# First loads split, first projection by halves of the context, and first casts dealt out anew, in a one-core attention and mixture kernel

### What is the reference?

```python
# x (4, 512, 512), ctx (4, 512, 256); Wq, Wk (128, 256), bq, bk (128); W_* (512, 512), W_gate (8, 512)
query = ctx @ Wq.T + bq
key = ctx @ Wk.T + bk
attention = softmax(query @ key.T)               # (4, 512, 512)
x = x + layernorm(x) @ attention.T
y = layernorm(x)
rw = softmax(top_k(y @ W_gate.T, 2).values)
x = x + relu(y @ W_up.T) @ W_down.T + sum(rw) * (y @ W_expert)
```

### What was edited?

- Loads: the weights of q and k are issued first; the context of batch 0 and the transposed x of batch 0 come in two halves each.
- First projection: it goes context half by context half. The first 128 columns of q have a PSUM bank of their own, and the cast of the other 384 columns no longer waits for the low part of the first 128.
- Casts: the second half of context 0 and the first half of context 1 are cast by ScalarE; VectorE casts the other halves, and its cast of the second half of transposed x comes after the second row maximum and not before it.
- TensorE's order: the first energies go ahead of the second projection; the four matmuls on zeros after the first transpose go, and the rest of the second projection is there instead; the mix of batch 0 takes attention tiles 0 and 1 for x tiles 0 and 1, then columns 0 to 255 for x tiles 2 and 3.
- Batch 0, later: the gates of tiles 0 and 1 stand between the experts of tiles 1 and 2; `y_low(0, 2)` precedes the first row maximum of batch 1, and `norm(0, 3)` precedes its first exponential.

```diff
@@ -114,6 +114,7 @@
+        ctx0b_in, xT0b_in = sem("ctx0b_in"), sem("xT0b_in")
...
@@ -125,10 +126,12 @@
+        ctx0a_hi_ready, ctx0b_hi_ready, ctx1_hi_ready = (
+            sem("ctx0a_hi_ready"), sem("ctx0b_hi_ready"), sem("ctx1_hi_ready"))
-        proj_ready = sem("proj_ready")
+        proj0_ready, proj_ready = sem("proj0_ready"), sem("proj_ready")
...
@@ -178,6 +182,8 @@
+        first_parts = ((1, slice(0, L), proj_bank(0, 1)), (0, slice(0, P), big[3]), (0, slice(P, L), proj_bank(0, 0)))
@@ -210,8 +216,7 @@
-                if b >= 1:
-                    sp.wait_ge(xT_split, b * 2)
+                sp.wait_ge(xT_split, b * 2)
@@ -234,10 +239,13 @@
                         sp.wait_ge(out_ready, b * LT + t + h + 1)
                         sp.dma_start(out[b, :, t, cols], base[:, t, cols]).then_inc(out_stored[t], 16)
-            load_ctx(0)
             sp.dma_start(wqkb[:], WqkbT).then_inc(wqk_in, 16)
+            sp.dma_start(ctx_sb[0][:, 0, :], ctxT[0][:, 0, :]).then_inc(ctx_in[0], 16)
+            sp.dma_start(ctx_sb[0][:, 1, :], ctxT[0][:, 1, :]).then_inc(ctx0b_in, 16)
             load_ctx(1)
-            load_xT(0)
+            sp.dma_start(xT_sb[:, halves[0], :], xT[0][:, halves[0], :]).then_inc(xT_in, 16)
+            sp.dma_start(xT_sb[:, halves[1], :], xT[0][:, halves[1], :]).then_inc(xT0b_in, 16)
             load_x(0)
             sp.dma_start(wexpg[:], Wexpg).then_inc(wexp_in, 16)
             sp.dma_start(wup[:], WupT).then_inc(wup_in, 16)
@@ -277,17 +285,17 @@
                             lambda c: hi[:, c, :], lambda c: lo[:, c, :], CT).then_inc(proj_ready, 1)
             def project_second_high():
-                pe.wait_ge(ctx_hi_ready, 2)
+                pe.wait_ge(ctx1_hi_ready, 2)
                 for i in range(2):
                     for c in range(CT):
                         pe.matmul(proj_bank(1, i)[:], wqk_hi[:, c, i, :], ctx_hi[1][:, c, :], start=(c == 0), stop=False)
+                        pe.matmul(proj_bank(1, i)[:], wqk_lo[:, c, i, :], ctx_hi[1][:, c, :], start=False, stop=False)
             def project_second_low():
                 pe.wait_ge(ctx_split, 2 * CT)
                 for i in range(2):
                     for c in range(CT):
-                        pe.matmul(proj_bank(1, i)[:], wqk_hi[:, c, i, :], ctx_lo[1][:, c, :], start=False, stop=False)
-                        mm = pe.matmul(proj_bank(1, i)[:], wqk_lo[:, c, i, :], ctx_hi[1][:, c, :],
+                        mm = pe.matmul(proj_bank(1, i)[:], wqk_hi[:, c, i, :], ctx_lo[1][:, c, :],
                                        start=False, stop=(c == CT - 1))
                     mm.then_inc(proj_ready, 1)
@@ -305,21 +313,29 @@
             def project_first():
-                pe.wait_ge(ctx_hi_ready, 1)
+                def hi_hi(c):
+                    for i, cols, to in first_parts:
+                        pe.matmul(to[:, cols], wqk_hi[:, c, i, :], ctx_hi[0][:, c, cols], start=(c == 0), stop=False)
+                def lo_hi(c):
+                    for i, cols, to in first_parts:
+                        pe.matmul(to[:, cols], wqk_lo[:, c, i, :], ctx_hi[0][:, c, cols], start=False, stop=False)
+                pe.wait_ge(ctx0a_hi_ready, 1)
                 pe.wait_ge(wqk_hi_ready, 1)
-                for i in (1, 0):
-                    for c in range(CT):
-                        pe.matmul(proj_bank(0, i)[:], wqk_hi[:, c, i, :], ctx_hi[0][:, c, :], start=(c == 0), stop=False)
+                hi_hi(0)
                 pe.wait_ge(wqk_split, 1)
-                for i in (1, 0):
-                    for c in range(CT):
-                        pe.matmul(proj_bank(0, i)[:], wqk_lo[:, c, i, :], ctx_hi[0][:, c, :], start=False, stop=False)
+                lo_hi(0)
+                pe.wait_ge(ctx0b_hi_ready, 1)
+                hi_hi(1)
+                lo_hi(1)
+                pe.wait_ge(ctx_split, 1)
+                for i, cols, to in first_parts:
+                    pe.matmul(to[:, cols], wqk_hi[:, 0, i, :], ctx_lo[0][:, 0, cols], start=False, stop=False)
                 pe.wait_ge(ctx_split, CT)
-                for i in (1, 0):
-                    for c in range(CT):
-                        mm = pe.matmul(proj_bank(0, i)[:], wqk_hi[:, c, i, :], ctx_lo[0][:, c, :],
-                                       start=False, stop=(c == CT - 1))
-                    mm.then_inc(proj_ready, 1)
+                for i, cols, to in first_parts:
+                    pe.matmul(to[:, cols], wqk_hi[:, 1, i, :], ctx_lo[0][:, 1, cols],
+                              start=False, stop=True).then_inc(proj0_ready, 1)
             def energies_first():
                 def high_part(m):
@@ -391,13 +407,14 @@
                     product(low(t)[:], lambda k: yT[:, k, rows], lambda k: yT[:, KT + k, rows],
                             lambda k: wexp_hi[:, k, :], lambda k: wexp_lo[:, k, :], KT).then_inc(expert_ready, 1)
-            def gates(b):
+            def gates(b, tiles):
                 if b == 0:
                     pe.wait_ge(wgate_split, 1)
                 pe.wait_ge(x2_ready, b * LT + LT)
-                pe.wait_ge(yT_in[LT - 1], times_sent(b, LT - 1) * 16)
-                for t in range(LT):
+                if tiles[-1] == LT - 1:
+                    pe.wait_ge(yT_in[LT - 1], times_sent(b, LT - 1) * 16)
+                for t in tiles:
                     rows = slice(t * P, t * P + P)
                     g = gate_bank[:, t * 2 * E:(t + 1) * 2 * E]
                     for k in range(KT):
@@ -439,45 +457,48 @@
             pe.wait_ge(zeros_ready, 1)
             keep_warm(high(0), 10)
             project_first()
+            energies_first()
             project_second_high()
-            energies_first()
-            project_second_low()
             pe.wait_ge(constants_ready, 2)
             turn_first(0)
-            keep_warm(low(0), 4)
+            project_second_low()
             pe.wait_ge(xT_hi_ready, 1)
             pe.wait_ge(xT0_hi_ready, 1)
-            pe.wait_ge(turned_hi_ready, 1)
-            for t in range(2):
-                for k in range(KT):
-                    pe.matmul(low(t)[:, 0:P], xT_hi[:, k, t * P:(t + 1) * P], attnT[:, k, 0:P], start=(k == 0), stop=False)
-            pe.wait_ge(turned_split, 1)
-            for t in range(2):
-                for k in range(KT):
-                    pe.matmul(low(t)[:, 0:P], xT_hi[:, k, t * P:(t + 1) * P], attnT[:, KT + k, 0:P], start=False, stop=False)
-            turn_first(1)
+            for m in range(2):
+                cols = slice(m * P, (m + 1) * P)
+                pe.wait_ge(turned_hi_ready, m + 1)
+                for t in range(2):
+                    for k in range(KT):
+                        pe.matmul(low(t)[:, cols], xT_hi[:, k, t * P:(t + 1) * P], attnT[:, k, cols],
+                                  start=(m == 0 and k == 0), stop=False)
+                pe.wait_ge(turned_split, m + 1)
+                for t in range(2):
+                    for k in range(KT):
+                        pe.matmul(low(t)[:, cols], xT_hi[:, k, t * P:(t + 1) * P], attnT[:, KT + k, cols],
+                                  start=False, stop=False)
+                if m == 0:
+                    turn_first(1)
             pe.wait_ge(xT_split, 2)
             for t in range(2):
                 for k in range(KT):
-                    pe.matmul(low(t)[:, 0:P], xT_lo[:, k, t * P:(t + 1) * P], attnT[:, k, 0:P], start=False, stop=(k == KT - 1))
+                    pe.matmul(low(t)[:, 0:2 * P], xT_lo[:, k, t * P:(t + 1) * P], attnT[:, k, 0:2 * P],
+                              start=False, stop=(k == KT - 1))
+            turn_first(2)
             for t in range(2, LT):
                 pe.wait_ge(exp_ready, t + 1)
-                mix_product(t, slice(0, P))
-            turn_first(2)
-            pe.wait_ge(turned_split, 2)
-            for t in range(LT):
-                mix_product(t, slice(P, 2 * P))
-                if t == 0:
-                    turn_first(3)
+                mix_product(t, slice(0, 2 * P))
+            turn_first(3)
             mix_first((0, 1, 2, 3))
             turn_y_first(0)
             energies(1, (0, 1, 2))
             turn_y_first(1)
             energies(1, (3,))
-            expert(0, (0, 1, 2))
-            gates(0)
+            expert(0, (0, 1))
+            gates(0, (0, 1))
+            expert(0, (2,))
+            gates(0, (2, 3))
             up(0)
             expert(0, (3,))
             down(0, (0, 1, 2, 3))
@@ -506,7 +527,11 @@
         def _(act):
             def ctx_high(b):
                 act.wait_ge(ctx_in[b % 2], 16 * (b // 2 + 1))
-                act.wait_ge(proj_ready, (b - 1) * 2)
+                if b == 2:
+                    act.wait_ge(proj0_ready, 3)
+                else:
+                    act.wait_ge(proj_ready, (b - 2) * 2)
                 nc.scalar.copy(ctx_hi[b % 2][:], ctx_sb[b % 2][:]).then_inc(ctx_hi_ready, 1)
             def xT_high(b, hs):
```

(64 more changed lines are left out.)

### Where does the old version spend its time?

How to read it: one execution, slowest core, us unless ns; L and a number is a source line. 1 busy time by engine, 2 the same in 40 slices (tenths; PEclk the granted TensorE clock), 3 DMA queues, 4 the chain that set the end, 5 groups by cost and what they waited for, 6 DMA issues and landing times.

```text
span 206.6 us, 3063 instructions
## 1 busy us (share of the span) xinstructions
PE 199.9 (97%) x1138; PEld 98.0 (47%) x1138; DVE 132.4 (64%) x303; ACT 88.9 (43%) x150; POOL 62.4 (30%) x66
## 2 busy tenths in 40 slices
PE   7988999999999999999999999999999999999994
PEld 2327984354444444454444444454444444544443
DVE  2695999989932588676842478875863693036322
ACT  3349967779600253847700072856600541044000
POOL 1279596918860122000680021000460321000000
PEclk9999999999999999999999999999999999999999
DMA  5997400599172122599053113398002059300022
GB/s 193 378 427 276 205 2 3 105 320 164 26 254 102 51 54 51 105 302 206 2 201 149 57 37 68 69 266 174 5 0 102 0 103 103 103 0 0 3 102 102
DMA packets 32223, 25.12 MB, mean 122 GB/s; under 512 B 27984, under 2 KB 28240, under 8 KB 30800
## 3 DMA queue, kind: packets, MB, share of 16 engines
q1 hardware_dynamic: 32208, 24.93, 43.3%
HBM read 13.91 MB, written 4.19 MB: 88 GB/s over the span
## 4 chain that ended last, share of the span: by engine, by line
PE 83%; DVE 11%; ACT 2%; DMA 2%; issue 1%; ACTq 0%; DVEq 0%
PE big L266 26%; PE big L268 26%; PE big L267 26%; PE big L437 2%; DMA yT<-y_hl 2%; DVE stats L749 1%; DVE x L746 1%; DVE attnT L714 1%; DVE row_max L695 1%; DVE stats L727 1%; DVE xT_hi L834 1%; PE big L404 1%; DVE qk_lo L682 1%; PE big L406 1%; ACT qk_hi L525 1%; DVE yT L766 1%
## 5 line engine op out<-in xcount | busy, mean ns | idle before, releaser
L563 ACT ACTIVATE x<-x,neg_mean 128x512 f32<-128x512 f32 x16 | 11.5, 719 | 54.0 <-DVE neg_mean L755 54.0
L927 POOL TENSOR_TENSOR xT_lo<-xT_sb,xT_hi 128x1024 f16<-128x1024 f32 x8 | 16.9, 2131 | 37.9 <-ACT xT_hi L517 37.2
L939 POOL TENSOR_TENSOR rstd<-var,minus_half 128x1 f32<-128x1 f32 x16 | 10.7, 668 | 53.8 <-DVE neg_mean L755 53.8
L266 PE MATMUL big<-attnT,xT_hi 128*128 128x512 f16 (+2 forms) x88 | 26.7, 316 | 0.0
L267 PE MATMUL big<-attnT,xT_hi 128*128 128x512 f16 (+2 forms) x88 | 26.7, 316 | 0.0
L268 PE MATMUL big<-attnT,xT_lo 128*128 128x512 f16 (+2 forms) x88 | 26.7, 316 | 0.0
L816 DVE SCALAR_TENSOR_TENSOR base<-big,base 128x512 f32<-128x512 f32 (+1 forms) x17 | 11.2, 660 | 24.2 <-PE big L268 24.2
L267 PE MATMUL big<-wdown_lo,hT_hi 128*128 128x512 f16 (+1 forms) x68 | 24.9, 366 | 0.0
L268 PE MATMUL big<-wdown_hi,hT_lo 128*128 128x512 f16 (+1 forms) x68 | 24.9, 366 | 0.0
L266 PE MATMUL big<-wdown_hi,hT_hi 128*128 128x512 f16 (+1 forms) x68 | 24.9, 366 | 0.0
L266 PE MATMUL big<-wexp_hi,yT 128*128 128x512 f16 x64 | 24.3, 379 | 0.4 <-DMA yT<-y_hl 0.4
(11 more groups left out here) (128 smaller groups left out, 341.2 us busy)
## 6 DMA issues: line engine op xcount, KB each, us to landing
xT_sb<-in_xT SPq DMA_DIRECT2D x4, 1024.0 KB, 4.9
x_sb<-in_x SPq DMA_DIRECT2D x4, 1024.0 KB, 5.7
out<-base SPq DMA_DIRECT2D x15, 256.0 KB, 2.4
ctx_sb<-in_ctxT SPq DMA_DIRECT2D x4, 512.0 KB, 6.4
wexpg<-in_Wexpg SPq DMA_DIRECT2D x1, 1040.0 KB, 12.5
wup<-in_WupT SPq DMA_DIRECT2D x1, 1024.0 KB, 14.4
wdown<-in_WdownT SPq DMA_DIRECT2D x1, 1024.0 KB, 8.2
wqkb<-in_WqkbT SPq DMA_DIRECT2D x1, 257.0 KB, 3.6
```

The source lines that it names most:

```text
L266: pe.matmul(bank_out, lhs_hi(k), rhs_hi(k), start=(k == 0), stop=False)
L563: nc.scalar.activation(x2[:, t, :], x2[:, t, :], ACT.Identity, bias=neg_mean2[:, b, t:t + 1]).then_inc(x2_centred, 1)
L927: nc.gpsimd.tensor_tensor(xT_lo[:, half, :], xT_sb[:, half, :], xT_hi[:, half, :], ALU.subtract).then_inc(xT_split, 1)
L939: nc.gpsimd.tensor_tensor(rstd2[:, b, t:t + 1], var2[:, b, t:t + 1], minus_half[:, 0:1], ALU.pow).then_inc(rstd2_ready, 1)
```

### What were the times without the change?

| | |
|---|---|
| time, median of 3 runs | 208.55 us (208.49 to 208.72) |
| the profiled execution's own time | 208.41 us |
| its span in the profile | 206.6 us |
| PE (TensorE matmul) busy | 199.9 us, 97% of the span |
| DVE (VectorE) busy | 132.4 us, 64% |
| ACT (ScalarE) busy | 88.9 us, 43% |
| POOL (GpSimd) busy | 62.4 us, 30% |
| HBM read, written | 13.91 MB, 4.19 MB |

### What was expected?

The prediction took one latency chain up to about 17 us, VectorE to 36 us and TensorE from 40 us as limits; 0.3 + 0.39 less some 0.1 gave 0.6 us saved: 207.9 us, range 207.1 to 208.6.

### Did it help?

Change in run time: +1.0%.

The changed kernel takes 210.60 us (median of 6 runs, 210.04 to 211.28) against 208.56 us of the kernel before beside it: ratio 1.0101, 95% interval 1.0082 to 1.0121. It is slower by about 2.0 us by the medians and 2.1 us by the ratio, which is worked out from the single runs; faster by 0.6 us was predicted. Its runs spread over 1.2 us, those of the kernel before beside it over 0.3 us.

What follows compares the result with a forecast made beforehand.

Steps and rivals of the forecast that it cites:

- TensorE is busy without a break from 40 us on: TensorE from 40 us on: full, so what is saved ahead of that point stays saved to the end, and no more.
- The earlier loads bring next to nothing: Start of the kernel: earlier loads gain almost nothing by themselves, as ten matmuls on zeros hold TensorE until 5.6 us.
- The cast of transposed x leaves the chain: 2.25 us cast between first two row maxima moved back; first attention transpose near 14.2 us instead of 16.13.
- Most of the lead is given back: Batch 1's low parts of q and k (25.05 us) and first residual (26.28 us) come only about 0.3 us earlier.
- Tighter dependence: The four attention transposes, high parts on ScalarE and low parts on VectorE follow more closely; no separate size given.
- VectorE limits up to 36 us: From about 17 to 36 us VectorE's pieces follow without a gap; after the first residual its chain is unchanged.
- The gates fill the 0.39 us wait for y tile 2: At 39.64 us TensorE's wait for transposed y tile 2 is filled by gates of tiles 0 and 1: 0.39 us saved.
- less 0.1 us for tile 3: Y tile 3's low part stands behind three maxima instead of two, costing some 0.1 us.
- strongest way to the other side: Late y tile 3 and low parts of W_up stall TensorE over 1 us before up product; kernel about 209.1 us.

### Why was the prediction wrong?

The changed kernel is slower because of the order in which TensorE now runs the first mix, with the order on ScalarE that goes with it (the high part of attention tile 1 ahead of the fourth exponential). The two were only ever changed together. With these two orders put back the time was 208.55 us, ratio 1.0002 (0.9992 to 1.0013) to the kernel before; with them alone put into the kernel before it was 212.17 us, ratio 1.0172. In the changed kernel and in that last one TensorE waits 0.7 us for the high part and 0.8 us for the low part of attention tile 1, and 1.4 us for the last tile's low part: 2.9 us. From the first attention transpose to the first residual the kernel before takes 10.15 us, the changed kernel 13.36 and the kernel before with the new order 13.39. The rest of the change comes out even: with the order put back the profiled span is 0.2 us shorter on average than in the kernel before, and 0.3 us more of the time lies outside the span. That 0.3 us came with every kernel that has the new loads; what causes it was not tested.

1. *TensorE is busy without a break from 40 us on, so what is won or lost ahead of that stays.* Right, in the wrong direction: the first residual came 1.58 us later (27.86 against 26.28 us), and 60 to 100 us was full as before. Of the rest, 0.3 us lies outside the span, and the profiled run has a wait of 0.46 us for one transposed y tile of the third batch. With the old order put back the profile has no such wait, with the last transpose moved it has 0.2 us; whether it comes by chance or from the shift wasn't settled.

2. *The earlier loads bring next to nothing, because ten matmuls on zeros hold TensorE until 5.6 us.* Right on the gain, but a cost was missed. The second half of the context, issued third, landed at about 6.0 us, where the whole context had landed at 4.1 us, and the zeros ended before it: TensorE's first matmul of the projection started at 4.93 us, and it then stood still for 0.6 us. That is not the rule: in the other five profiles of kernels with these loads the projection started at 5.4 us, and one of them has such a wait, of 0.4 us. In the six profiles the cast that waits for that half began between 5.58 and 6.39 us. The wider spread of the changed kernel's times, 1.2 us against 0.3 us beside it, may come from this; no run isolated it.

3. *The cast of transposed x leaves the chain, and the first transpose starts near 14.2 us.* Right: 14.50 us, against 16.13. The first normalization came 2.2 us earlier (13.10 against 15.27 us), as forecast; the first exponential only 0.1 us (12.02 against 12.15), as it had never stood behind the cast. The cast itself took 1.18 us instead of 2.34.

4. *Most of the lead is given back, and the low parts of q and k and the first residual come 0.3 us earlier.* This step failed, in its size and so in its sign. The lead of 1.6 us became a lag of 1.6 us: 3.2 us were given back where the forecast had 1.6 (a lead of 1.9, of which 0.3 was to stay). "Tighter dependence" was named and never priced against TensorE's queue; the forecast took VectorE for the limit from 17 us on, with its pieces one behind another. In the kernel before that is nearly so from 20 us on. In the changed kernel VectorE itself is idle for 1.60 us ahead of the reciprocal and the low part of tile 1, for 0.87 us ahead of that of tile 2 and for 1.77 us ahead of that of tile 3: the limit is now the way of each tile from TensorE through ScalarE and VectorE back to TensorE.

   Tile 1 now stands directly behind its own transpose, so TensorE stands still while ScalarE (0.60 us) and VectorE (0.69 us) work on it. Before, tile 0's products for x tiles 2 and 3 lay in between. VectorE's order adds the 0.8 us: ScalarE's high part of tile 1 was moved ahead of the fourth exponential, but VectorE kept the reciprocal that waits for this exponential ahead of its low part of tile 1. With VectorE's two pieces exchanged that wait of TensorE was gone, and the way from the first transpose to the first residual 0.74 us shorter. The Trainium skill, in "PSUM — Partial Sum Buffer", section "Engine vs sequencer instructions", says that the queues of ScalarE, VectorE and GpSimd are strictly first in, first out; the trace agrees, with the high part done at 18.2 us, the reciprocal at 18.92 us and only then the low part, at 19.00 us.

   The last transpose went behind all of the products of x tiles 2 and 3, and its own way, 0.6 + 0.7 us and the handovers, had nothing to cover it: 1.4 us. With that transpose one tile earlier this wait was gone, the way to the first residual 1.31 us shorter and the time 209.48 us instead of 210.60.

5. *VectorE limits up to 36 us, and its chain behind the first residual is unchanged.* Behind the residual that held: it came 1.58 us late and the first transpose of y 1.51. Ahead of it VectorE was not the limit in the changed kernel (step 4), and as soon as the mix order did not limit, GpSimd did, which makes a power that the first residual needs. In the changed kernel itself GpSimd idled 1.97 us ahead of that power, so its lateness cost nothing there. The low parts of the second context began at 11.35 us instead of 8.93, those of x were made in one piece from 14.24 us, and the scaling of the expert weights ran from 18.55 us instead of 16.66. With the old mix order VectorE's low parts of q and k were 0.83 us early and the residual only 0.13 us, after 0.62 us of waiting for GpSimd. With one of GpSimd's four scalings left out as well (1.55 us of GpSimd's work, which leaves that weight tile unscaled), the residual came at 25.35 us and the kernel took 207.92 us, ratio 0.9980 (0.9964 to 0.9996). That this is close to the 207.9 us predicted for the change itself is chance: it is another kernel.

6. *The gates fill the 0.39 us wait for y tile 2, less 0.1 us for tile 3.* The wait went, and one of 0.34 us for tile 3 came in its place: its low part ended 2.4 us later than before, 0.8 us more than the general shift. From the first residual to the start of the up product (44.69 us, against 43.05) the lag grew from 1.58 to 1.64 us, so this part brought nothing instead of 0.3 us. It was read from the traces alone; undoing it wasn't tried. The forecast's strongest way to the other side, tile 3 stalling TensorE by over 1 us, had the right tile and a third of the size, and wasn't what made the kernel slower.

### What carries over to other kernels?

Where a matrix engine waits for its own output to come back through two other engines, put at least that way's length of independent matmuls (here 1.4 us) between the transpose and its use, and the last transpose of a stage before its last products. Bringing the start of a stage forward is worth nothing if the same change takes that cover out. When a piece is moved forward in one engine's order, move its partner forward in the next engine's, and follow the third engine, idle in the old profile, to see whether its slack (here 2.3 us on GpSimd) survives.

### What did the runs show of the hardware?

VectorE's cast of 128x1024 from float32 to float16 took 0.69 us with GpSimd idle, 2.34 us when it started at 12.04 us beside a GpSimd operation that ended at 13.82 us, and 1.18 us when it started at 12.98 us beside one that ended at 13.62 us. In both cases it ended 0.54 to 0.56 us after GpSimd's operation did, as if it had begun only then. The Trainium skill, in "SBUF — State Buffer", section "SBUF: two separate sides", describes such a lock: the two engines share a pair of ports, which VectorE takes in its modes that use two ports, or with two SBUF inputs beside a GpSimd operation that reads SBUF, and whichever starts first holds it for its whole instruction. These casts agree with that. The case of two SBUF inputs does not come out here: in the kernel before VectorE's low part of y, which has them, started at 35.69 us, inside a row of four GpSimd scalings from 35.20 to 42.07 us, and took 0.74 us; in the changed kernel it took 0.90 us in such a place, not the 1.2 us or more of a full block (the profile's spans of GpSimd are rough). So the saving of 1.2 us on the cast came from where it stood beside GpSimd's work, not from the cast being smaller.

The first half of a split load didn't land earlier than the whole: the first context half, issued second, landed at 4.1 to 4.5 us in the six profiles, where the whole context, twice the size and issued first, had landed at 4.1 us. Splitting and issue order were not tested apart.
